# The last copies and stores of a mixture-of-experts kernel: result banks change engines, the last one leaves in two pieces

## The chip, the cores and the metric

The kernel runs on one core of a Trainium2 chip (trn2). Times are device microseconds of one execution; the time of a kernel is the median of several runs. PE is TensorE, ACT is ScalarE, DVE is VectorE, POOL is GpSimd, SP is SyncE, which here does nothing but issue DMAs and wait for them. PSUM banks hold 128x512 numbers of 32 bits.

## What is computed

The input x is 32 sequences of 32 rows with 256 numbers each. A matrix picked by an index mixes the 32 rows of a sequence; the result goes through a layer of eight experts, of which each token uses two, and one shared expert; the input is added at the end.

```python
w = weights[conditions]
xf = einsum('bct,bcd->bdt', x, w).reshape(-1, 256)        # 1024 tokens
scores = sigmoid(xf @ gate_w.T)
_, sel = top_k(scores + expert_bias, 2)
for e in range(8):
    h = silu(rin @ w1[e].T) * (rin @ w3[e].T)
    out_sorted += m * (h @ w2[e].T)
shared = silu(xf @ sw1.T) * (xf @ sw3.T) @ sw2.T
return x + routed + shared
```

## The kernel before

The 1024 tokens lie along the free axis in two groups of 512 (`GT`), and the 256 channels of the result in two halves of 128 (`KT`, index m). Each (m, g) has a PSUM bank of its own for the whole kernel, `out_ps[m][g]`; here they are called bank 00, 10, 01 and 11 (m first, then g). Into them all experts and the shared one are summed, and the residual is added there too.

Every engine has its own program, written out by hand, and they meet by semaphores. Experts that serve tokens run in turns, two steps per turn (one for each group). A step of TensorE is twelve matmuls up (into `a_ps`, `b_ps`) and six down (L599, into `out_ps`). VectorE makes `sa`, `sb` and `hidden`; ScalarE makes `silu` and rounds `hidden` to `hid_hi` (L318); VectorE then makes the remainder `hid_lo` (L447). The matmuls of a step down need both halves.

After the last turn only the down matmuls of two steps are left, first group 0, then group 1. Their order is made so that bank 0g is finished two matmuls ahead of bank 1g; each finished bank raises the semaphore `summed` by one. Then come four copies of a whole bank to `result` in SBUF: ScalarE copies the banks of m = 0 (00 and 01, L377 and L378), VectorE those of m = 1 (10 and 11, L523 and L524). SyncE stores each as it is ready (L249), in the order 00, 10, 01, 11, and waits for all four to land. A store moves 128 rows of 2 KB.

On VectorE the last `hid_lo` stands just ahead of its first copy; on ScalarE the last `hid_hi` stands there, which VectorE's `hid_lo` waits for.

Of the kernel before, what the change touches and what calls it, by code (L numbers as in the profile page):

```python
# [39 lines left out]
KT = DIM // P  # L40
TOKENS = BATCH * CH
TILES = TOKENS // P
PER_TILE = P // CH
GROUPS = 2
GT = TOKENS // GROUPS
# [7 lines left out]
KEY_BASE = float(2 ** 23)  # L53
HBUFS = 4
WARM_UP = 30


def adaln_ffn_kernel(nc, x, index, cond_w, bias, gate, weights, residual, scratch, out):
    with ExitStack() as ctx:
        def sb(name, shape, dt=F32):  # L60
            return ctx.enter_context(nc.sbuf_tensor(name, shape, dt))

        def psum(name, shape):
            return ctx.enter_context(nc.psum_tensor(name, shape, F32))

        def sem(name):
            return ctx.enter_context(nc.semaphore(name))
# [51 lines left out]
        result = sb("result", [P, KT, TOKENS])  # L119
# [6 lines left out]
        out_ps = [[psum(f"out_ps{m}{g}", [P, GT]) for g in range(GROUPS)] for m in range(KT)]  # L126
# [50 lines left out]
        summed = sem("summed")  # L177
# [5 lines left out]
        result_ready = [sem(f"result_ready{m}") for m in range(KT)]  # L183
        out_stored = sem("out_stored")
# [3 lines left out]
        def pairs_to_run(engine):  # L188
            engine.wait_ge(order_ready, 2)
            return engine.value_load(pairs[0:1, 0:1], min_val=1, max_val=PAIRS)  # L190
# [9 lines left out]
        def expert_of(engine, turn):  # L200

            engine.wait_ge(order_ready, 1)
            at = turn - 1
            cell = order[0:1, at:at + 1] if isinstance(at, int) else order[0:1, bass.ds(at, 1)]
            return engine.value_load(cell, min_val=0, max_val=EXPERTS - 1)
# [7 lines left out]
        @block.sync  # L213
        def _(sp):
            sp.dma_start(index_sb[:], index).then_inc(index_loaded, 16)
            sp.dma_start(x_in[:, 0:GTILES, :], x[:, 0:GTILES, :]).then_inc(x_loaded[0], 16)

            sp.wait_ge(gather_started, 1)
            sp.dma_start(x_in[:, GTILES:TILES, :], x[:, GTILES:TILES, :]).then_inc(x_loaded[1], 16)
            sp.dma_start(gate_in[:], gate).then_inc(gate_loaded, 16)  # L220
            sp.dma_start(bias_sb[:], bias.partition_broadcast(P)).then_inc(gate_loaded, 16)
            sp.dma_start(w_in[:, 0, :], weights[:, 0, :]).then_inc(shared_loaded, 16)
            for e in (1, 1 + PAIRS):
                sp.dma_start(w_in[:, e:e + PAIRS, :], weights[:, e:e + PAIRS, :]).then_inc(routed_loaded, 16)
            sp.dma_start(residual_sb[:], residual).then_inc(residual_loaded, 16)
            sp.wait_ge(chosen_t_ready, 1)
            sp.dma_start(scratch, chosen_t[:]).then_inc(scale_written, 16)

            rows = scratch.rearrange("(e t) c -> e (t c)", e=EXPERTS)

            def load_scale(turn, cell, loaded):
                e = expert_of(sp, turn)
                sp.dma_start(scale[:, cell, :], rows[bass.ds(e, 1), :].to_broadcast([P, TOKENS])).then_inc(loaded, 16)

            sp.wait_ge(scale_written, 16)
            load_scale(1, 0, first_scale_loaded)
            load_scale(2, 1, scale_loaded)
            running = pairs_to_run(sp)

            def load_scales(i):  # L240
                sp.wait_ge(scale_loaded, i * 32 - 16)
                for turn in (i * 2 + 1, i * 2 + 2):
                    load_scale(turn, turn - 1, scale_loaded)

            further_pairs(sp, running, load_scales)
            for g in range(GROUPS):
                for m in range(KT):
                    sp.wait_ge(result_ready[m], g + 1)
                    sp.dma_start(out[:, m, g * GT:(g + 1) * GT],  # L249
                                 result[:, m, g * GT:(g + 1) * GT]).then_inc(out_stored, 16)  # L250
            sp.wait_ge(out_stored, 16 * GROUPS * KT)

        @block.gpsimd
        def _(pool):
# [45 lines left out]
        @block.scalar  # L300
        def _(act):
            def w13_high(slot, source):
                for which in range(2):
                    part = slice(which * W1, (which + 1) * W1)
                    act.copy(w13_hi[slot][:, part], w_in[:, source, part]).then_inc(w13_hi_ready, 1)  # L305

            def w2_high(slot, source):
                act.copy(w2_hi[slot][:], w_in[:, source, W13:WCOLS]).then_inc(w2_hi_ready, 1)  # L308

            def silu_step(n, k):  # L310
                act.wait_ge(sa_ready, n - 1)
                act.wait_ge(hidden_ready, n - 1)
                act.activation(silu[k % 2][:], sa[k % 2][:], ACT.Silu).then_inc(silu_ready, 1)  # L313

            def high_step(n, k):

                act.wait_ge(hidden_ready, n + 1)
                act.copy(hid_hi[k % HBUFS][:], hidden[k % 2][:]).then_inc(hid_hi_ready, 1)  # L318


            act.wait_ge(warm_zeroed, 1)
            act.activation(warm_out[:], warm[:, 0:1], ACT.Sigmoid).then_inc(sigmoid_loaded, 1)

            act.wait_ge(diag_zeroed, 1)
            act.wait_ge(cond_turned_ready, 1)
            act.copy(diag_block(0, 3), turned[:, 0:GTILES, :, 3]).then_inc(diag_ready[0], 1)
            for j in (2, 3):
                act.copy(diag_block(1, j), turned[:, GTILES:TILES, :, j]).then_inc(diag_ready[1], 1)
            act.wait_ge(gate_loaded, 32)
            act.wait_ge(gate_zeroed, 1)  # L330
            act.copy(gate_split[:, :, 0:EXPERTS], gate_in[:]).then_inc(gate_hi_ready, 1)
            act.wait_ge(shared_loaded, 16)
            w13_high(0, 0)
            w2_high(0, 0)

            for g in range(GROUPS):
                for m in range(KT):
                    act.wait_ge(mixed_ready, g * KT + m + 1)
                    act.copy(xt_hi[:, m, g * GT:(g + 1) * GT], out_ps[m][g][:]).then_inc(xt_hi_ready, 1)
            for g in range(GROUPS):  # L340
                act.wait_ge(logit_done, g + 1)
                act.copy(logit_t[:, g * GT:(g + 1) * GT], logit_ps[g][0:2 * EXPERTS, :]).then_inc(logit_t_ready, 1)
            act.wait_ge(logit_ready, 1)
            act.activation(score[:], logit[:], ACT.Sigmoid).then_inc(score_ready, 1)

            act.wait_ge(ab_ready, 1)
            act.activation(silu[0][:], a_ps[0][:], ACT.Silu).then_inc(silu_ready, 1)
            high_step(0, 0)
            act.wait_ge(ab_ready, 3)
            act.activation(silu[1][:], a_ps[1][:], ACT.Silu).then_inc(silu_ready, 1)  # L350
            act.wait_ge(routed_loaded, 32)
            w13_high(1, bass.ds(expert_of(act, 1) + 1, 1))
            high_step(1, 1)
            running = pairs_to_run(act)

            def pair(turn):


                first, then, next_ = (expert_of(act, turn + k) for k in range(3))
                n = turn * 2  # L360
                silu_step(n, 2)
                w13_high(0, bass.ds(then + 1, 1))
                high_step(n, 2)
                w2_high(1, bass.ds(first + 1, 1))
                silu_step(n + 1, 3)
                high_step(n + 1, 3)
                silu_step(n + 2, 4)
                w13_high(1, bass.ds(next_ + 1, 1))
                high_step(n + 2, 4)
                w2_high(0, bass.ds(then + 1, 1))  # L370
                silu_step(n + 3, 5)
                high_step(n + 3, 5)

            pair(1)
            further_pairs(act, running, lambda i: pair(i * 2 + 1))
            for g in range(GROUPS):
                act.wait_ge(summed, running * 8 + (2 * g + 1))  # L377
                act.copy(result[:, 0, g * GT:(g + 1) * GT], out_ps[0][g][:]).then_inc(result_ready[0], 1)  # L378

        @block.vector  # L380
        def _(dve):
# [128 lines left out]
            running = pairs_to_run(dve)  # L510
# [8 lines left out]
            pair(0)  # L519
            further_pairs(dve, running, pair)  # L520

            for g in range(GROUPS):
                dve.wait_ge(summed, running * 8 + (2 * g + 2))  # L523
                dve.tensor_copy(result[:, 1, g * GT:(g + 1) * GT], out_ps[1][g][:]).then_inc(result_ready[1], 1)  # L524

        @block.tensor
        def _(pe):
            pe.wait_ge(warm_zeroed, 1)
            for _ in range(WARM_UP):
                pe.matmul(a_ps[0][:], warm[:, 0:P], warm[:], start=True, stop=True)  # L530
# [166 lines left out]
```

## Time and profile before

| | before |
|---|---|
| median of 3 runs | 65.17 us (65.0 to 65.25) |
| profiled execution, its own time | 64.68 us |
| its span, first to last instruction | 62.9 us |
| TensorE busy | 57.1 us, 91% |
| VectorE busy | 40.4 us, 64% |
| ScalarE busy | 26.6 us, 42% |
| four stores of the result | 256 KB each, 2.5 us from issue to landing (median) |

The profile is of one execution. The span leaves out what lies ahead of the first instruction and behind the last, some 1.8 us here. A busy share is a mean over the whole span and says nothing of the last microseconds, in which TensorE has ended.

### The profile page before, as it was taken

The numbers are of one execution on the slowest core, as the hardware profiler recorded it, in microseconds if no ns is written. First come the engines' busy times: TensorE is split into PE (matmuls) and PEld (weight loads), VectorE is DVE, ScalarE is ACT, GpSimd is POOL, SyncE is SP. The second block draws the span as 40 slices with busy tenths as digits, with TensorE's granted clock in tenths as the row PEclk, the third lists the DMA queues.
The fourth block names the chain that finished last, engine by engine and source line by source line (L and its number), as shares of the span: only waits on it lengthen the run. The fifth ranks groups of instructions, "written<-read, shape, count | busy, mean of one in ns | idle before, by whom it ended". The sixth has DMA issues, their size and how long they took to land.

```text
span 62.9 us, 905 instructions
## 1 busy us (share of the span) xinstructions
PE 57.1 (91%) x261; PEld 42.3 (67%) x261; DVE 40.4 (64%) x83; ACT 26.6 (42%) x53; POOL 15.8 (25%) x29
## 2 busy tenths in 40 slices
PE   2999995999999999999999999999999999999600
PEld 0334435997688575888887788887888888887200
DVE  3500498285059795945999999869397584886500
ACT  5400019966357248000881647137641265407300
POOL 1370000930000005300393066400940038400000
PEclk9999999999999999999999999999999999999998
DMA  0478799999980000388209740000000000000592
GB/s 0 115 258 289 138 412 414 430 414 446 396 360 16 0 8 13 94 245 211 117 16 274 195 193 0 0 0 0 10 5 0 0 0 10 0 0 0 224 361 82
DMA packets 2486, 9.03 MB, mean 144 GB/s; under 512 B 592, under 2 KB 656, under 8 KB 2096
## 3 DMA queue, kind: packets, MB, share of 16 engines
q1 hardware_dynamic: 2432, 8.83, 39.2%
q0 software_dynamic: 48, 0.13, 0.9%
q8 instruction: 3, 0.05, 0.3%
q14 instruction: 3, 0.02, 0.1%
HBM read 7.88 MB, written 1.08 MB: 142 GB/s over the span
## 4 chain that ended last, share of the span: by engine, by line
PE 78%; DMA 10%; DVE 5%; issue 1%
PE a_ps L576 23%; PE out_ps L599 22%; PE b_ps L576 22%; DMA cond_rows<-cond_w,index_sb 7%; PE out_ps L538 6%; DVE cond_turned L386 3%; DMA index_sb<-index 3%; PE a_ps L548 1%; PE b_ps L548 1%; DVE cond_diag L390 1%; DVE result L524 1%; PE out_ps L610 1%; PE out_ps L620 0%; PE out_ps L625 0%
## 5 line engine op out<-in xcount | busy, mean ns | idle before, releaser
L277 POOL TENSOR_TENSOR w_lo<-w_in,w_hi 128x256 fp32r<-128x256 f32 x12 | 9.7, 829 | 34.8 <-ACT w_hi L305 34.8
L318 ACT CAST hid_hi<-hidden 128x512 fp32r<-128x512 f32 x10 | 6.2, 621 | 10.3 <-DVE hidden L503 8.8
L530 PE MATMUL a_ps<-warm 128*128 128x512 bf16 x30 | 8.2, 442 | 1.2 <-DVE warm L382 1.2
L447 DVE TENSOR_TENSOR hid_lo<-hidden,hid_hi 128x512 fp32r<-128x512 f32 x10 | 7.9, 793 | 2.1 <-ACT hid_hi L318 2.1
L313 ACT ACTIVATE silu<-sa 128x512 f32<-128x512 f32 x8 | 5.1, 633 | 9.7 <-DVE sa L496 9.7
L496 DVE TENSOR_TENSOR sa<-a_ps,scale 128x512 f32<-128x512 f32 x8 | 5.5, 686 | 4.8 <-PE a_ps L576 3.2
L576 PE MATMUL a_ps<-xt_hi,w_hi 128*128 128x512 f32 x20 | 8.0, 398 | 0.1
L576 PE MATMUL b_ps<-xt_hi,w_hi 128*128 128x512 f32 x20 | 7.9, 397 | 0.0
L599 PE MATMUL out_ps<-hid_hi,w_hi 128*128 128x512 f32 x20 | 7.9, 396 | 0.0
L599 PE MATMUL out_ps<-hid_hi,w_lo 128*128 128x512 f32 x20 | 7.9, 396 | 0.0
L576 PE MATMUL b_ps<-xt_lo,w_hi 128*128 128x512 f32 x20 | 7.9, 395 | 0.0
L576 PE MATMUL a_ps<-xt_lo,w_hi 128*128 128x512 f32 x20 | 7.8, 392 | 0.0
L530 PEld LDWEIGHTS a_ps<-warm 128*128 128x128 bf16 x30 | 3.3, 112 | 5.7 <-issue 2.1
L503 DVE TENSOR_TENSOR hidden<-silu,sb 128x512 f32<-128x512 f32 x8 | 6.3, 782 | 0.8
L599 PE MATMUL out_ps<-hid_lo,w_hi 128*128 128x512 f32 x20 | 6.7, 400 | 0.0
L576 PE MATMUL a_ps<-xt_hi,w_lo 128*128 128x512 f32 x20 | 6.5, 398 | 0.0
L576 PE MATMUL b_ps<-xt_hi,w_lo 128*128 128x512 f32 x20 | 6.2, 391 | 0.0
L500 DVE TENSOR_TENSOR sb<-b_ps,scale 128x512 f32<-128x512 f32 x8 | 5.5, 683 | 0.1
L386 DVE STREAM_TRANSPOSE cond_turned<-cond_rows 32x1024 f32<-32x1024 f32 x1 | 1.9, 1947 | 4.7 <-DMA cond_rows<-cond_w,index_sb 4.7
L576 PEld LDWEIGHTS a_ps<-xt_hi,w_hi 128*128 128x128 f32 x20 | 3.8, 188 | 1.4 <-issue 0.5
L305 ACT CAST w_hi<-w_in 128x256 fp32r (+1 forms) x12 | 4.2, 398 | 1.0 <-DVE order L470 1.0
L282 POOL TENSOR_TENSOR w_lo<-w_in,w_hi 128x256 fp32r<-128x256 f32 x5 | 4.2, 847 | 1.3 <-ACT w_hi L308 1.1
(80 smaller groups left out, 74.6 us busy)
## 6 DMA issues: line engine op xcount, KB each, us to landing
w_in<-weights SPq DMA_DIRECT2D x2, 1536.0 KB, 8.7
scale<-scratch SPq DMA_DIRECT2D x4, 512.0 KB, 4.7
x_in<-x SPq DMA_DIRECT2D x2, 512.0 KB, 4.0
residual_sb<-residual SPq DMA_DIRECT2D x1, 1024.0 KB, 12.2
out<-result SPq DMA_DIRECT2D x4, 256.0 KB, 2.5
w_in<-weights SPq DMA_DIRECT2D x1, 384.0 KB, 4.1
scratch<-chosen_t SPq DMA_DIRECT2D x1, 32.0 KB, 1.8
index_sb<-index SPq DMA_DIRECT2D x1, 0.1 KB, 1.6
```

The costliest lines, as they stand in the source:

```text
L277: pool.tensor_tensor(w13_lo[slot][:, part], w_in[:, source, part], w13_hi[slot][:, part].bitcast(F32), ALU.subtract).then_inc(w13_lo_ready, 1)
L282: pool.tensor_tensor(w2_lo[slot][:], w_in[:, source, W13:WCOLS], w2_hi[slot][:].bitcast(F32), ALU.subtract).then_inc(w2_lo_ready, 1)
L305: act.copy(w13_hi[slot][:, part], w_in[:, source, part]).then_inc(w13_hi_ready, 1)
L313: act.activation(silu[k % 2][:], sa[k % 2][:], ACT.Silu).then_inc(silu_ready, 1)
L318: act.copy(hid_hi[k % HBUFS][:], hidden[k % 2][:]).then_inc(hid_hi_ready, 1)
L447: dve.tensor_tensor(hid_lo[k % HBUFS][:], hidden[k % 2][:], hid_hi[k % HBUFS][:].bitcast(F32), ALU.subtract).then_inc(hid_lo_ready, 1)
L496: dve.tensor_tensor(sa[k % 2][:], a_ps[k % 2][:], span, ALU.mult).then_inc(sa_ready, 1)
L500: dve.tensor_tensor(sbb[k % 2][:], b_ps[k % 2][:], span, ALU.mult).then_inc(sb_ready, 1)
L503: dve.tensor_tensor(hidden[k % 2][:], silu[k % 2][:], sbb[k % 2][:], ALU.mult).then_inc(hidden_ready, 1)
L530: pe.matmul(a_ps[0][:], warm[:, 0:P], warm[:], start=True, stop=True)
L576: last = pe.matmul(bank[:], wv[slot][:, col:col + HID], xv[:, m, g * GT:(g + 1) * GT], start=(i == 0), stop=(i == len(passes) - 1))
L599: last = pe.matmul(out_ps[m][g][:], wv[slot][:, m * P:(m + 1) * P], hv[k % HBUFS][:], start=first and i in (0, 2), stop=final and hv is hi ...
```

## The change

The copies change engines: VectorE takes the banks of m = 0 (00, then 01), ScalarE those of m = 1 (10, then 11). Bank 11 is copied in two pieces of 256 columns. SyncE stores 00, 10, 01 and the first piece of 11; the second piece is stored by ScalarE itself, which waits for its own copy first. SyncE waits for five stores.

```diff
+FIRST_GROUP, SECOND_GROUP = slice(0, GT), slice(GT, TOKENS)
+LAST = (slice(GT, GT + GT // 2), slice(GT + GT // 2, TOKENS))
...
-            for g in range(GROUPS):
-                for m in range(KT):
-                    sp.wait_ge(result_ready[m], g + 1)
-                    sp.dma_start(out[:, m, g * GT:(g + 1) * GT],
-                                 result[:, m, g * GT:(g + 1) * GT]).then_inc(out_stored, 16)
-            sp.wait_ge(out_stored, 16 * GROUPS * KT)
+            for m, i, part in ((0, 1, FIRST_GROUP), (1, 1, FIRST_GROUP), (0, 2, SECOND_GROUP), (1, 2, LAST[0])):
+                sp.wait_ge(result_ready[m], i)
+                sp.dma_start(out[:, m, part], result[:, m, part]).then_inc(out_stored, 16)
+            sp.wait_ge(out_stored, 16 * 5)
...
-            for g in range(GROUPS):
-                act.wait_ge(summed, running * 8 + (2 * g + 1))
-                act.copy(result[:, 0, g * GT:(g + 1) * GT], out_ps[0][g][:]).then_inc(result_ready[0], 1)
+            act.wait_ge(summed, running * 8 + 2)
+            act.copy(result[:, 1, FIRST_GROUP], out_ps[1][0][:]).then_inc(result_ready[1], 1)
+            act.wait_ge(summed, running * 8 + 4)
+            for part in LAST:
+                act.copy(result[:, 1, part], out_ps[1][1][:, part.start - GT:part.stop - GT]).then_inc(result_ready[1], 1)
+            act.wait_ge(result_ready[1], 3)
+            act.dma_start(out[:, 1, LAST[1]], result[:, 1, LAST[1]]).then_inc(out_stored, 16)
...
-            for g in range(GROUPS):
-                dve.wait_ge(summed, running * 8 + (2 * g + 2))
-                dve.tensor_copy(result[:, 1, g * GT:(g + 1) * GT], out_ps[1][g][:]).then_inc(result_ready[1], 1)
+            for g, part in enumerate((FIRST_GROUP, SECOND_GROUP)):
+                dve.wait_ge(summed, running * 8 + (2 * g + 1))
+                dve.tensor_copy(result[:, 0, part], out_ps[0][g][:]).then_inc(result_ready[0], 1)
```

The end of VectorE's program before, with the numbers of the buffers in the names (`out_ps10` is bank 10) and the semaphores that each instruction waits for:

```order
L503 TENSOR_TENSOR hidden1<-silu1,sb1 128x512 [waits sb_ready,silu_ready]
L447 TENSOR_TENSOR hid_lo1<-hidden1,hid_hi1 128x512 [waits hid_hi_ready]
L195 UNCONDITIONAL_BRANCH
L523 ISA
L524 COPY result<-out_ps10 128x512 [waits summed]
L523 REGISTER_ALU
L524 COPY result<-out_ps11 128x512 [waits summed]
```

The same place on VectorE with the change:

```order
L508 TENSOR_TENSOR hidden1<-silu1,sb1 128x512 [waits sb_ready,silu_ready]
L452 TENSOR_TENSOR hid_lo1<-hidden1,hid_hi1 128x512 [waits hid_hi_ready]
L198 UNCONDITIONAL_BRANCH
L528 ISA
L529 COPY result<-out_ps00 128x512 [waits summed]
L528 REGISTER_ALU
L529 COPY result<-out_ps01 128x512 [waits summed]
```

The copy behind `hid_lo` is now that of bank 00, the first to be finished and the first to be stored. The end of ScalarE's program before:

```order
L318 CAST hid_hi1<-hidden1 128x512 [waits hidden_ready]
L195 UNCONDITIONAL_BRANCH
L377 ISA
L378 COPY result<-out_ps00 128x512 [waits summed]
L377 REGISTER_ALU
L378 COPY result<-out_ps01 128x512 [waits summed]
```

The same place on ScalarE with the change:

```order
L319 CAST hid_hi1<-hidden1 128x512 [waits hidden_ready]
L198 UNCONDITIONAL_BRANCH
L377 ISA
L378 COPY result<-out_ps10 128x512 [waits summed]
L379 REGISTER_ALU
L381 COPY result<-out_ps11 128x256 [waits summed]
L381 COPY result<-out_ps11 128x256
L383 DMA out<-result 128x256 [waits result_ready1]
```

ScalarE has three copies in place of two, and a DMA to issue behind them. Nothing else moves on any engine.

## Rows read from the trace of the kernel before

**Rows 1.** Chain of waits, from 50 us to the end: start, us, what.

```profile
7 pieces in order of time: start us, us, what
54.95 4.23 PE out_ps L599 x18
59.17 0.02 issue
59.20 0.69 DVE result L524
```

**Rows 2.** Timeline of all engines from 53 us on: start, us, engine, line, operation.

```profile
56.51 0.62 ACT L318 CAST hid_hi<-hidden 128x512 fp32r<-128x512 f32 x1 [1.54 <-DVE hidden L503]
...
56.90 0.39 PE L599 MATMUL out_ps<-hid_lo,w_hi 128*128 128x512 f32 x1
...
57.16 0.69 DVE L447 TENSOR_TENSOR hid_lo<-hidden,hid_hi 128x512 fp32r<-128x512 f32 x1 [0.69 <-ACT hid_hi L318]
57.33 0.59 ACT L378 COPY result<-out_ps 128x512 f32<-128x512 f32 x1 [0.20 <-PE out_ps L599]
57.36 0.40 PE L599 MATMUL out_ps<-hid_lo,w_hi 128*128 128x512 f32 x1
...
57.80 0.69 DVE L524 COPY result<-out_ps 128x512 f32<-128x512 f32 x1
...
58.30 0.39 PE L599 MATMUL out_ps<-hid_lo,w_hi 128*128 128x512 f32 x1
...
58.73 0.59 ACT L378 COPY result<-out_ps 128x512 f32<-128x512 f32 x1 [0.81 <-PE out_ps L599]
58.76 0.40 PE L599 MATMUL out_ps<-hid_lo,w_hi 128*128 128x512 f32 x1
59.20 0.69 DVE L524 COPY result<-out_ps 128x512 f32<-128x512 f32 x1 [0.71 <-PE out_ps L599]
```

**Rows 3.** SyncE's stores in short windows: start, us, count; us to landing; final wait.

```profile
57.94 0.35 SPq L249 DMA_DIRECT2D out<-result  x1
...
57.94 0.92 SPq L249 DMA_DIRECT2D out<-result  x2
...
59.34 0.33 SPq L249 DMA_DIRECT2D out<-result  x1
...
59.91 0.33 SPq L249 DMA_DIRECT2D out<-result  x1
...
L249 SPq DMA_DIRECT2D out<-result x4: 332/341/352, 57.9 to 59.9; - x4
...
out<-result SPq DMA_DIRECT2D x1, 256.0 KB, 2.3
...
out<-result SPq DMA_DIRECT2D x1, 256.0 KB, 2.6
...
SPq L59 <- DMA out<-result: 2.2, 1, 2.2
```

**Rows 4.** Busy time by window; the last columns are PEclk, DMA share, GB/s.

```profile
57.90:58.80 0.90, 0.90 (x6) 0.68 (x4) 0.59 (x1) 0.09 (x2) 0.00 (x0) 1.00 0.01 2
58.80:61.70 2.90, 0.36 (x2) 0.00 (x0) 0.69 (x1) 0.51 (x1) 0.00 (x0) 1.00 1.00 359
61.70:62.90 1.20, 0.00 (x0) 0.00 (x0) 0.00 (x0) 0.00 (x0) 0.00 (x0) 0.81 0.02 5
```

**Rows 5.** Timeline, VectorE, two instructions behind each other.

```profile
53.61 0.69 DVE L496 TENSOR_TENSOR sa<-a_ps,scale 128x512 f32<-128x512 f32 x1 [1.04 <-PE a_ps L576]
...
54.22 0.78 DVE L447 TENSOR_TENSOR hid_lo<-hidden,hid_hi 128x512 fp32r<-128x512 f32 x1
```

**Rows 6.** Groups of instructions, ScalarE, shapes apart: busy us, mean ns.

```profile
L305 ACT CAST w_hi<-w_in 128x256 fp32r x10 | 3.5, 397 | 1.0 <-DVE order L470 1.0
L308 ACT CAST w_hi<-w_in 128x256 fp32r x4 | 1.6, 402 | 0.0
```

**Rows 7.** Timeline, SyncE, three issues behind each other.

```profile
3.64 0.33 SPq L219 DMA_DIRECT2D x_in<-x  x1
4.01 0.43 SPq L220 DMA_DIRECT2D gate_in<-gate  x1
4.48 1.20 SPq L221 DMA_DIRECT2D bias_sb<-bias  x1
```

**Rows 8.** DMA queues, 57 to 63 us, then 23.4 to 23.9 us.

```profile
DMA packets 576, 1.05 MB, mean 175 GB/s; under 512 B 64, under 2 KB 64, under 8 KB 576
...
q1 hardware_dynamic: 576, 1.05, 48.7%
...
DMA packets 80, 0.03 MB, mean 66 GB/s; under 512 B 16, under 2 KB 80, under 8 KB 80
...
q1 hardware_dynamic: 80, 0.03, 27.3%
```

## The prediction

> **What bounds the kernel now.** I read three views in this order: the chain that ended last, the timeline of the last six microseconds, and the busy share of the DMA engines over the same stretch. The chain says that TensorE works without a gap until 59.17 and that a VectorE copy ends it [rows 1]; so up to there only TensorE could be shortened, and the change leaves every matmul, and every instruction ahead of the last copies, as it is. The whole question is the 3.7 us after it, from 59.2 to the span's end at 62.9, of which the chain shows only the copy.
>
> In that stretch four stores of 256 KB leave the core. The timeline gives when each could start: the four result banks are finished by matmuls that end at 57.29 (bank 00: 56.90 + 0.39), 57.76 (bank 10), 58.69 (bank 01) and 59.16 (bank 11) [rows 2]. Each copy starts 0.04 us behind its bank and takes 0.59 us on ScalarE or 0.69 us on VectorE [rows 2]. SyncE issues the stores at 57.94, 58.52 (58.86 less 0.34), 59.34 and 59.91, each within 0.03 us of the end of its copy; the first lands 2.3 us after its issue, the last 2.6, at 62.5, and the span ends 0.4 us later [rows 3].
>
> At first sight this is a chain of last matmul, last copy, last store. The windows say otherwise: from 58.80 to 61.70 all 16 DMA engines are busy at a share of 1.00 and move 359 GB/s, and outside that window hardly anything moves [rows 4]. 2.90 us at 359 GB/s is 1.04 MB, the whole output. So the stores are one unbroken stream. It begins 0.86 us after the first issue (58.80 less 57.94), and every later store is already in the queue when the engines get to it: the second is there at 58.52 + 0.86 = 59.38, the first's quarter of the stream (0.725 us) ends at 59.53; the third is there at 60.20, wanted at 60.25; the fourth at 60.77, wanted at 60.98. **The end is thus set by when the first store is issued, plus 2.90 us of stream**, not by the last copy; the last store was 0.2 us early. This agrees with the landings: 2.3 us for the first, with nothing ahead of it, 2.6 us for the last.
>
> **Part 1: the banks change engines. +0.58 us.** Bank 00 was copied by ScalarE, idle at that moment: start 57.33, end 57.92, store at 57.94 [rows 2, 3]. It now falls to VectorE. VectorE's order is kept, and ahead of the copy stands the last hid_lo, which starts at 57.16 and takes 0.69 us; it can't be passed, nor start earlier, since it waits for ScalarE's hid_hi [rows 2]. VectorE instructions with nothing to wait for have started 0.61 us apart (53.61 and 54.22) [rows 5], so the copy starts between 57.77 and 57.85, where hid_lo ends; I take 57.80, where VectorE's copy of bank 10 started in this very place. It ends at 58.49 and the store is issued at 58.52. ScalarE, for its part, now waits for bank 10 and is done at 57.80 + 0.59 = 58.39, but SyncE issues in order and waits for bank 00 first, so this buys nothing. The first store moves from 57.94 to 58.52: +0.58 (0.55 to 0.63).
>
> What of this is absorbed? Only idle time of the DMA engines could absorb it, and there is at most 0.05 to 0.2 us between the stores' arrival and the moment they are wanted, all of it on the early side; a share of 1.00 has no gap to give back. The stream would start at 59.38.
>
> **Part 2: bank 01 on VectorE. 0.** Its matmul ends at 58.69, VectorE is free at 58.49; copy 58.73 to 59.42, issue 59.45 against 59.34. The store is there at 60.31, wanted at 59.38 + 2 x 0.725 = 60.83. Hidden by 0.5 us. Were that cover gone, it would cost 0.1.
>
> **Part 3: bank 11 in two pieces on ScalarE. 0.** Half a bank has no row; the nearest are ScalarE's 128x256 casts, 0.40 us, and half of the whole copy, 0.29 [rows 2, 6]. I take 0.40, since the shape is the same. Pieces end at 59.60 and 60.00. SyncE issues the first behind the store of bank 01; issues have stood 0.37 us apart (3.64 and 4.01) [rows 7], so at 59.82, and it is there at 60.68, wanted at 61.56. Hidden by 0.9 us.
>
> **Part 4: ScalarE issues the last piece. 0.** At 60.02, there at 60.88; the engines have finished the seven eighths ahead of it at 59.38 + 2.54 = 61.92. Cover: 1.04 us. No DMA in the trace is issued by ScalarE. Bounds: an issue like SyncE's 0.33, and like its dearest, 1.20 for the bias [rows 3, 7], so 0.87 more at most, still under the cover. Nothing is queued behind it on ScalarE. ScalarE's added wait is for its own copy.
>
> **Part 5: smaller packets. +0.12 us.** A row of the last bank leaves as two packets of 1 KB in place of one of 2 KB; 128 rows over 16 engines makes 8 more packets per engine. Of the four stores the page of the stretch has 576 packets (512 with data, 64 small), 48.7% of 16 x 6 us, so 46.8 us in all, some 91 ns for a data packet; the store of scratch has 64 packets of 512 B and 16 small ones in 27.3% of 16 x 0.5 us = 2.18 us, at most 34 ns each [rows 8]. A third of the way from 34 to 91 gives 53 ns for 1 KB. 8 x (2 x 53 - 91) = 120 ns. Bounds: 0, if only bytes count (not below it, since the bytes stay the same); 8 x 34 = 270 ns, if every packet more costs what one of 512 B costs.
>
> **Sum.** 0.58 + 0.12 = +0.70 us. The profiled execution took 64.68 us (span 62.9), so it would become 65.38, its span 63.6. That execution lies 0.5 us under the median of the three runs; the difference carries over: 65.17 + 0.70 = **65.87 us**, 1.1% slower. With its bounds (0.55 to 0.90), and 0.15 for the runs' own spread, 65.6 to 66.2. A measurement of this kernel can tell about 0.5%, 0.33 us, from no change.
>
> **Rival 1, the end follows the last issue: no change.** The last store would land a fixed time behind its issue whatever stands ahead. ScalarE's issue at 60.02 plus 2.3 to 2.6 us gives 62.3 to 62.6, against 62.5 now: -0.2 to +0.1, a time of 65.0 to 65.3. For it: all four landings lie within 0.3 us of each other [rows 3]. Against it: the share of 1.00, and that the last landing is the longest.
>
> A rule of the Trainium skill takes this side. In "DMA: Bandwidth & Descriptors", section "Anatomy of one DMA", a DMA costs about 2.0 us plus its bytes over 436 GB/s, fitted on another issuing path than this kernel's; by it the last store before would land at 59.91 + 2.0 + 0.6 = 62.5, just where it does, and the last piece after at 60.02 + 2.0 + 0.3 = 62.3, a gain of 0.2 in place of a loss of 0.70. The trace agrees with it in the last store and for the first (2.3 us) gives less than its 2.6.
>
> **Rival 2, the short pieces pay: faster.** This is rival 1 with both halves at half price: ScalarE's pieces take 0.29 each, so the last issue comes at 59.81, and a piece of 128 KB lands 0.36 us (an eighth of the stream) earlier than a whole store's 2.3. It lands at 61.75, -0.76 us, 64.4; with the 0.40 of the casts, -0.55, 64.6. It decides if the engines had time to spare ahead of the last store, or if a second issuer's store runs beside the first's rather than in turn with it. 0.58 us of lost head start must first be made good, and the rows show no spare time [rows 4].
>
> **Rival 3, ScalarE's first store is slow: slower still.** From 1.04 us of extra delay on, each microsecond more adds one to the end. 1.5 us would make +1.2, 66.3. For it only that no row shows such an issue.
>
> **How the numbers follow.** Forecast 0.68, rival 1 0.17, rival 2 0.08, rival 3 0.07. The range of 65.1 to 66.3 holds the forecast with its bounds and most of rival 1, and leaves out rival 2 and the worst of rival 3. Slower by over 0.5% (above 65.50): nearly all of the forecast and rival 3, 0.70. Within 0.5%: rival 1 and the low end of the forecast, 0.21. Faster: rival 2 and a little of rival 1, 0.09.
>
> **What would show it.** The first issue at 58.52 rather than 57.94; the first bytes at 59.4; a share of about 1.00 for some 3.0 us after that, to 62.4; the span 63.6; a landing of the last piece that is longer than 2.6 us, since it queues (from 60.02 to about 63.2). I am wrong if the engines' share falls below 1.00 anywhere in the stream and it still ends by 61.8, if two issuers get more than 359 GB/s together, or if VectorE's copy of bank 00 starts before 57.7.

## The result, and the profile after

| | before | with the change |
|---|---|---|
| median of 6 runs | 65.2 us | 65.88 us |
| ratio, 95% interval | | 1.0108 (1.0073 to 1.0142) |
| profiled execution, its own time | 64.68 us | 65.76 us |
| its span | 62.9 us | 64.0 us |
| end of the last matmul | 59.16 us | 59.55 us |
| from there to the end of the span (tail) | 3.7 us | 4.4 us |

The change makes the kernel 1.1% slower: +0.68 us by the medians, forecast +0.70. One of the six runs with the change fell in a slower state (67.01 us); the medians hold all runs, the ratio and its interval leave that one out. The two profiled spans differ by more, 1.1 us, and 0.4 us of that lies ahead of what was changed: the last matmul itself ends 0.39 us later. The profiled execution before was a quick one, 0.5 us under its median; that with the change lies 0.1 us under its own. What makes the early program differ by tenths from profile to profile isn't shown: VectorE waited 2.0 us for the first rows of `scale` here and 1.6 before, but in a second profile of the change it waited 1.0 us and the last matmul still ended at 59.47. So in all that follows times are read from the end of the last matmul, and the tail behind it is what is compared.

The timeline of the profile after, the last copies of all engines and the last matmuls; columns as in [rows 2]:

```profile
57.55 0.69 DVE L452 TENSOR_TENSOR hid_lo<-hidden,hid_hi 128x512 fp32r<-128x512 f32 x1 [0.69 <-ACT hid_hi L319]
...
58.16 0.68 DVE L529 COPY result<-out_ps 128x512 f32<-128x512 f32 x1
58.19 0.59 ACT L378 COPY result<-out_ps 128x512 f32<-128x512 f32 x1 [0.67 <-PE out_ps L604]
...
59.12 0.69 DVE L529 COPY result<-out_ps 128x512 f32<-128x512 f32 x1 [0.28 <-PE out_ps L604]
59.15 0.40 PE L604 MATMUL out_ps<-hid_lo,w_hi 128*128 128x512 f32 x1
59.59 0.65 ACT L381 COPY result<-out_ps 128x256 f32<-128x256 f32 x2 [0.81 <-PE out_ps L604]
```

VectorE's copy of bank 00 starts 0.61 us behind the start of its `hid_lo`, as forecast, and ends at 58.84. In [rows 2] ScalarE's copy of this bank ended 1.24 us ahead of the end of the last matmul (57.92 against 59.16); here it ends 0.71 ahead.

The stores of the profile after, from the timeline of SyncE and ScalarE and from the DMA issues (us to landing at the end), as in [rows 3]:

```profile
58.87 0.36 SPq L251 DMA_DIRECT2D out<-result  x1
...
60.24 0.45 SPq L251 DMA_DIRECT2D out<-result  x1
60.26 0.38 ACTq L383 DMA_DIRECT2D out<-result  x1
...
out<-result SPq DMA_DIRECT2D x1, 256.0 KB, 2.3
...
out<-result SPq DMA_DIRECT2D x1, 128.0 KB, 3.0
out<-result ACTq DMA_DIRECT2D x1, 128.0 KB, 3.3
```

The first issue stands 0.68 us ahead of the last matmul's end, in [rows 3] 1.22 us: **0.54 us of head start are gone**. The first store still lands in 2.3 us. The two last pieces have half of the bytes each and take 3.0 and 3.3 us where the whole last store took 2.6: they have to wait for the engines. All stores count on one semaphore, and landings are put down to issues in their order, so which of the two took 3.3 us can't be told from these rows.

The DMA queues tell the order. SyncE's stores are in q1, ScalarE's piece is alone in q10; packets, MB, share of 16 engines, from 61.8 to 62.2 us and then from 62.5 to 62.8:

```profile
q10 hardware_dynamic: 94, 0.10, 76.2%
q1 hardware_dynamic: 40, 0.04, 30.1%
...
q1 hardware_dynamic: 65, 0.05, 52.5%
q10 hardware_dynamic: 5, 0.00, 1.7%
```

So ScalarE's piece, which was issued last, did not stand behind all of SyncE's: most of it was moved ahead of SyncE's last packets, and SyncE's queue was the last one to be empty.

The windows of the profile after, columns as in [rows 4]:

```profile
58.90:59.70 0.80, 0.65 (x3) 0.19 (x1) 0.58 (x1) 0.11 (x1) 0.00 (x0) 1.00 0.00 0
59.70:62.70 3.00, 0.00 (x0) 0.00 (x0) 0.11 (x1) 0.53 (x2) 0.00 (x0) 1.00 1.00 348
62.70:63.97 1.27, 0.00 (x0) 0.00 (x0) 0.00 (x0) 0.00 (x0) 0.00 (x0) 1.00 0.02 4
```

Again nothing before, a share of 1.00, and little behind. The stream is 3.0 us long at 348 GB/s, in [rows 4] 2.9 at 359. It starts 0.83 us behind the first issue, before 0.86, and behind it come 1.27 us, before 1.20. The tail is longer by 0.54 us of start, less 0.03, and 0.1 us of stream, and 0.07 us behind the stream: 0.68 us.

### The profile page after: what moved, and what is told of

It is laid out like the page before. It is cut to its first block, busy times and chain, and to the rows that moved or that the text cites. A ratio compares the mean times of both kernels' runs of the same rounds, so it can differ in the third digit from the quotient of the medians.

```text
span 64.0 us, 907 instructions
## 1 busy us (share of the span) xinstructions
PE 58.2 (91%) x261; PEld 42.6 (67%) x261; DVE 40.4 (63%) x83; ACT 26.7 (42%) x54; POOL 15.8 (25%) x29
## 4 chain that ended last, share of the span: by engine, by line
PE 91%; ACT 1%; issue 1%; DVE 0%
PE a_ps L581 23%; PE out_ps L604 22%; PE b_ps L581 22%; PE a_ps L535 14%; PE out_ps L543 6%; PE b_ps L553 1%; PE a_ps L553 1%; ACT result L381 1%; PE out_ps L615 1%; DVE warm L387 0%; PE out_ps L625 0%; PE out_ps L630 0%
## 5 line engine op out<-in xcount | busy, mean ns | idle before, releaser
L278 POOL TENSOR_TENSOR w_lo<-w_in,w_hi 128x256 fp32r<-128x256 f32 x12 | 9.7, 828 | 35.0 <-ACT w_hi L306 35.0
L535 PE MATMUL a_ps<-warm 128*128 128x512 bf16 x30 | 9.2, 483 | 1.2 <-DVE warm L387 1.2
L604 PEld LDWEIGHTS out_ps<-hid_hi,w_hi 128*128 128x128 f32 x20 | 3.8, 188 | 1.3 <-issue 0.3
```

The source lines that it names most:

```text
L278: pool.tensor_tensor(w13_lo[slot][:, part], w_in[:, source, part], w13_hi[slot][:, part].bitcast(F32), ALU.subtract).then_inc(w13_lo_ready, 1)
L604: last = pe.matmul(out_ps[m][g][:], wv[slot][:, m * P:(m + 1) * P], hv[k % HBUFS][:], start=first and i in (0, 2), stop=final and hv is hi ...
```

## The experiments

The forecast rests on one theory, here the **stream theory**: the end is the first store's issue, plus 0.86 us, plus the bytes at what the engines move. Its main rival is the **last-issue theory**: the end is a fixed time behind the last issue. A third possibility is that something in the parts costs by itself (the copies on the other engine, ScalarE as an issuer). "Same" below is at the 0.5% that can be told.

### The whole change again

> The whole change again, beside its single parts on the same chip. Stream theory (the end is the first store's issue, plus 0.86 us, plus the bytes at about 360 GB/s): +0.68 us over before, ratio 1.0105. Last-issue theory (the end is a fixed time behind the last issue): as the first measurement was +0.68, it needs another cause in the last piece, since its issue comes only 0.1 to 0.3 us later.

Measured: 65.9 us against 65.13, ratio 1.0101 (1.0063 to 1.0139). The last-issue theory has no cause for this: the last issue, 60.26 in the profile above, is 0.71 us behind the last matmul, before it was 0.75.

### The engines swapped, nothing else

```diff
-                act.wait_ge(summed, running * 8 + (2 * g + 1))
-                act.copy(result[:, 0, ...], out_ps[0][g][:]).then_inc(result_ready[0], 1)
+                act.wait_ge(summed, running * 8 + (2 * g + 2))
+                act.copy(result[:, 1, ...], out_ps[1][g][:]).then_inc(result_ready[1], 1)
...
-                dve.wait_ge(summed, running * 8 + (2 * g + 2))
-                dve.tensor_copy(result[:, 1, ...], out_ps[1][g][:]).then_inc(result_ready[1], 1)
+                dve.wait_ge(summed, running * 8 + (2 * g + 1))
+                dve.tensor_copy(result[:, 0, ...], out_ps[0][g][:]).then_inc(result_ready[0], 1)
```

> Only the engines are swapped (VectorE 00 and 01, ScalarE 10 and 11); the last bank is copied and stored whole, all stores by SyncE. Stream theory: the first issue moves from 57.94 to 58.52 by the clock of the profile before, so +0.58 us, and the stream stays 2.90 us long. Last-issue theory: ScalarE's whole copy of bank 11 ends at 59.79 in place of VectorE's 59.89, so -0.1 us.

Measured: 65.75 us against 65.13, ratio 1.0094 (1.0057 to 1.0131), so +0.6 us. Its chain of waits gives the last matmul's end (59.61), the timeline the four issues (the last one at 60.29), its windows the stream:

```profile
59.61 0.02 issue
59.64 0.58 ACT result L378
```

```profile
58.92 1.82 SPq L249 DMA_DIRECT2D out<-result  x4
```

```profile
59.75:62.65 2.90, 0.00 (x0) 0.00 (x0) 0.11 (x1) 0.47 (x1) 0.00 (x0) 0.96 1.01 360
```

The last copy indeed ends sooner, 0.61 us behind the last matmul in place of 0.73, and it gains nothing. The stream is as long as before and begins 0.14 us behind the last matmul; in [rows 4] it began 0.36 us ahead of it (58.80 against 59.16). The last-issue theory had -0.1 us; it falls for whole stores.

### The last bank split, nothing else

The lines of VectorE and ScalarE against the kernel before; SyncE's stores are those of the change.

```diff
-            for g in range(GROUPS):
-                dve.wait_ge(summed, running * 8 + (2 * g + 2))
-                dve.tensor_copy(result[:, 1, g * GT:(g + 1) * GT], out_ps[1][g][:]).then_inc(result_ready[1], 1)
+            dve.wait_ge(summed, running * 8 + 2)
+            dve.tensor_copy(result[:, 1, FIRST_GROUP], out_ps[1][0][:]).then_inc(result_ready[1], 1)
+            dve.wait_ge(summed, running * 8 + 4)
+            for part in LAST:
+                dve.tensor_copy(result[:, 1, part],
+                                out_ps[1][1][:, part.start - GT:part.stop - GT]).then_inc(result_ready[1], 1)
...
+            act.wait_ge(result_ready[1], 3)
+            act.dma_start(out[:, 1, LAST[1]], result[:, 1, LAST[1]]).then_inc(out_stored, 16)
```

> Only the last bank is split: the engines copy the banks that they copied before, VectorE copies bank 11 in two pieces, SyncE stores the first, ScalarE the second. Stream theory: the first issue stays at 57.94, the stream gets 8 more packets per engine, so +0.12 us (0 to 0.27). Last-issue theory: the last issue at about 59.95 against 59.91 and half the bytes behind it, so -0.3 us. A slow first store of ScalarE would show here too, as +0.3 or more.

Measured: 65.28 us against 65.13, ratio 1.0006 (0.9973 to 1.0038): same. Windows of this kernel, its issues, and the landing of its last piece:

```profile
59.25:62.25 3.00, 0.38 (x2) 0.00 (x0) 0.76 (x2) 0.53 (x1) 0.00 (x0) 1.00 0.99 349
```

```profile
58.41 2.23 SPq L251 DMA_DIRECT2D out<-result  x4
60.45 0.38 ACTq L381 DMA_DIRECT2D out<-result  x1
...
out<-result ACTq DMA_DIRECT2D x1, 128.0 KB, 2.6
```

With the old engines and the split the stream starts 0.39 us ahead of the last matmul's end (59.64), as in [rows 4] (0.36), and is 3.0 us long. So the split lengthens the stream by 0.1 us and gives nothing that can be measured, and ScalarE's first store is no slower than others: its issue took 0.38 us. The -0.3 us of the last-issue theory lies outside the interval, whose lower end is -0.18 us.

### All stores issued by SyncE

Against the kernel with the change:

```diff
-            for m, i, part in (..., (1, 2, LAST[0])):
+            for m, i, part in (..., (1, 2, LAST[0]), (1, 3, LAST[1])):
...
-            act.wait_ge(result_ready[1], 3)
-            act.dma_start(out[:, 1, LAST[1]], result[:, 1, LAST[1]]).then_inc(out_stored, 16)
```

> The change with the last piece stored by SyncE, so nothing is issued by ScalarE. Stream theory: the piece is issued at about 60.2 in place of 60.02 and waits in the queue anyway, so the same as the whole change, within 0.1 us. If ScalarE's issue or a second ring costs or gives time, it differs from the whole change: last-issue theory +0.2 us over it.

Measured: 65.86 us against 65.13, ratio 1.0101 (1.0069 to 1.0132); the whole change had 1.0101. Who issues the last piece makes no difference that can be measured.

### Only the first store late

```diff
-            for g in range(GROUPS):
-                for m in range(KT):
+            for m, g in ((1, 0), (0, 0), (0, 1), (1, 1)):
```

> The kernel before with the copies untouched; SyncE alone changes: it stores bank 10 first and then bank 00, so the first issue has to wait for VectorE's copy (58.52 in place of 57.94), and the last two stores are issued when they were. Stream theory: +0.58 us, as for the swap of engines alone. Rival (the swap costs something in the copies or on the engines, or the end follows the last issue): 0.

Measured: 65.83 us against 64.98, ratio 1.0102 (1.0055 to 1.015). By the ratio that is +0.7 us, by the medians +0.85; the tail is 64.1 - 59.90 = 4.2 us against 3.7. No copy is touched here, and the last two stores have the order that they had. The loss is at least that of the swap, so nothing is left that the copies would have to cost by their engine. The first and the last issue of this kernel, and its windows:

```profile
59.24 0.36 SPq L248 DMA_DIRECT2D out<-result  x1
...
60.64 0.42 SPq L248 DMA_DIRECT2D out<-result  x1
```

```profile
60.10:63.00 2.90, 0.00 (x0) 0.00 (x0) 0.51 (x1) 0.00 (x0) 0.00 (x0) 1.00 1.00 359
```

The window begins 0.2 us behind the last matmul's end (59.90) and is the stream of [rows 4], only later. The first issue is 0.66 us ahead of the last matmul's end in place of 1.22. The last issue is 0.74 us behind it, before 0.75: it stood still while the end moved.

### The first store later still

```diff
-            for g in range(GROUPS):
-                for m in range(KT):
+            for m, g in ((0, 1), (0, 0), (1, 0), (1, 1)):
```

> The kernel before with SyncE alone changed: it stores bank 01 first, then 00, 10 and 11, so nothing leaves before ScalarE's second copy is done. First issue 59.34 in place of 57.94 by the clock of the profile before, the last one about 60.45 in place of 59.91 (three more issues of 0.37 us). Stream theory: the end moves with the first issue, +1.4 us, tail behind the last matmul 5.1 us against 3.7. Last-issue theory: +0.5 us.

Measured: 66.49 us against 65.14, ratio 1.0224 (1.0168 to 1.028), +1.35 us by the medians. Chain, timeline and windows of this kernel:

```profile
59.53 0.02 issue
59.55 0.69 DVE result L523
```

```profile
59.70 1.82 SPq L248 DMA_DIRECT2D out<-result  x4
```

```profile
60.60:63.50 2.90, 0.00 (x0) 0.00 (x0) 0.00 (x0) 0.00 (x0) 0.00 (x0) 0.95 0.99 355
```

The first issue is 0.17 us behind the last matmul's end in place of 1.22 ahead: 1.39 us later, for a tail of 64.6 - 59.53 = 5.1 us against 3.7. The four issues take 1.82 us without a pause, so the last one starts at about 61.1, 0.8 us later than before and not the 0.5 that I had worked out; the end moved by 1.4, one for one with the first issue and not with the last.

### Half of the bytes, without and with the swap

Both kernels leave half of each bank unstored, so their output is incomplete.

```diff
-                sp.dma_start(out[:, m, g * GT:(g + 1) * GT],
-                             result[:, m, g * GT:(g + 1) * GT]).then_inc(out_stored, 16)
+                sp.dma_start(out[:, m, g * GT:g * GT + GT // 2],
+                             result[:, m, g * GT:g * GT + GT // 2]).then_inc(out_stored, 16)
```

> The kernel before, but each store moves only the first 256 columns of its bank, so half of the output is never written. Four stores of 128 KB need about 1.6 us of stream in place of 2.9. Stream theory: the engines now wait for the stores, the end is the last issue (59.91) + 0.86 + 0.4 us + the 1.2 us behind the last packet, 62.35 against 62.9: -0.5 us. Last-issue theory: the fixed time stays and only the last store's own bytes shrink, -0.3 us at most.

> The swap of engines alone, again with only half of each bank stored (half of the output is never written). Stream theory: 1.6 us of stream from 59.38 on ends at 60.98, just ahead of the last store's own 60.68 + 0.4, so the head start no longer matters and ScalarE's shorter last copy even gains: the same as the half-byte kernel without the swap, or 0.1 us less. Rival (the swap costs something by itself): +0.6 us over that kernel, as with all bytes.

Measured: 64.36 us without the swap against 64.98, ratio 0.9904 (0.9872 to 0.9937); 64.67 us with it, 0.9932 (0.9904 to 0.9961). Without the swap that is -0.6 us, and at least -0.4: nearer to the -0.5 of the stream theory than to the -0.3 at most of the other. The windows without the swap, over its whole stream:

```profile
59.20:61.40 2.20, 0.39 (x2) 0.00 (x0) 0.69 (x1) 0.54 (x1) 0.00 (x0) 1.00 0.60 210
```

The share is 0.60: now the engines wait for stores. The swap that costs 0.94% with all bytes costs 0.28% with half of them, with some 0.4% to either side by the two intervals. The tails are 62.6 - 59.60 = 3.0 and 63.1 - 60.00 = 3.1 us. The rival's +0.6 us is outside this; whether nothing remains of the swap or some 0.1 to 0.3 us is open, and the small gain that I had expected isn't there.

### Versions meant to gain: group 0 first

If the head start is what counts, the banks of group 0 should be finished earlier. The last three steps down of TensorE can change places: group 0's final one ahead of the previous turn's group 1. ScalarE's last `hid_hi` and VectorE's last `hid_lo` then stand behind the early copies, and within a final step the three matmuls of m = 0 come first.

```diff
-                    passes = passes[0:3] + [(w2_hi, hid_lo, 0)] + passes[3:4] + [(w2_hi, hid_lo, 1)]
+                    passes = passes[0:2] + [(w2_hi, hid_lo, 0)] + passes[2:4] + [(w2_hi, hid_lo, 1)]
...
-            for g in range(GROUPS):
-                down_step(running * 2, n + g, g, 0, final=True)
+            down_step(running * 2, n, 0, 0, final=True)
+            down_step(None, None, 3, 1, ready=n)
+            down_step(running * 2, n + 1, 1, 0, final=True)
```

> A version meant to gain: TensorE finishes banks 00 and 10 ahead of the previous turn's last six down matmuls, so both are copied (ScalarE, VectorE) and stored 1.5 us earlier; bank 01 gets its three matmuls first (finished 0.23 us earlier); VectorE copies 01 and ScalarE 11, all stores whole and by SyncE. Stream theory: the engines are free when bank 01's store comes (issue 59.20, there 60.06); the last two take 1.45 us from there, to 61.52 against 61.70 before: -0.2 us. Last-issue theory: last issue 59.82 against 59.91, -0.1 us. A delay of the last hid_lo on VectorE behind the early copy would cost up to 0.7 us.

Measured: 65.24 us against 64.98, ratio 1.0031 (0.9996 to 1.0066): no gain. The first wait for `scale` was 2.4 us, the last matmul ended at 59.89.

> The early-group version once more. Its tail behind the last matmul was 3.5 us against 3.7, as expected, but its median stood 0.3% over before, and in its profile VectorE had waited 2.4 us for the first scale rows against 1.6 to 2.0 in others. If that wait was chance, the median comes out 0.1 to 0.2 us under before and the wait under 2.0; if the early group causes it, both stay.

Measured: 64.94 us against 65.06, ratio 1.0006 (0.9973 to 1.0039), the first wait for `scale` 1.4 us. In this second profile the last matmul ends at 59.64; its windows, and the last store with its landing:

```profile
57.60:59.10 1.50, 1.50 (x8) 1.18 (x7) 0.81 (x2) 0.02 (x1) 0.00 (x0) 1.00 0.89 336
59.10:60.45 1.35, 0.54 (x3) 0.11 (x1) 0.58 (x1) 0.59 (x1) 0.00 (x0) 1.00 0.04 15
60.45:61.95 1.50, 0.00 (x0) 0.00 (x0) 0.00 (x0) 0.00 (x0) 0.00 (x0) 1.00 0.93 348
```

```profile
60.29 0.33 SPq L250 DMA_DIRECT2D out<-result  x1
...
out<-result SPq DMA_DIRECT2D x1, 256.0 KB, 2.5
```

One stream has become two, with 1.35 us between them in which the engines do next to nothing. The tail is 3.5 us in both profiles, 0.2 under before, as expected. By the 0.86 us of [rows 3] and [rows 4] the second stream begins when bank 01's store is there, so the end now hangs on that store and the 1.5 us of stream behind it. The last-issue theory had -0.1 us here, too near to tell the two apart.

The same with banks 01 and 11 in two pieces each, the last one stored by ScalarE:

> The early-group version, with banks 01 and 11 each copied and stored in two pieces of 256 columns; SyncE issues all but the last piece, ScalarE that one. Here the engines are idle when bank 01's first piece comes, so by the stream theory earlier arrival and smaller last stores pay: pieces are there at 59.74, 60.11, 60.45 and 60.75 by the clock of the profile before and take 0.4 us each, end at 61.3 against 61.70: -0.4 us, tail behind the last matmul 3.3 us against 3.7. Last-issue theory in the whole change's reading (splitting brings nothing, as seen so far): the same as the early-group version, tail 3.5.

Measured: 64.96 us against 65.06, ratio 0.9995 (0.9963 to 1.0027): same. The tail is 63.4 - 59.60 = 3.8 us, where I had expected 3.3. A miss, and the timeline shows a part of it:

```profile
59.64 0.65 ACT L385 COPY result<-out_ps 128x256 f32<-128x256 f32 x2 [2.06 <-PE out_ps L619]
```

```profile
59.39 0.81 SPq L250 DMA_DIRECT2D out<-result  x2
...
59.77 0.43 SPq L250 DMA_DIRECT2D out<-result  x1
...
60.24 0.45 SPq L250 DMA_DIRECT2D out<-result  x1
60.31 0.38 ACTq L388 DMA_DIRECT2D out<-result  x1
```

The first piece of bank 11 is copied by about 60.0 and issued at 60.24, since SyncE is busy with the piece before it until 60.20: I had taken 0.33 to 0.37 us for an issue, and the second and third in this row took 0.43 and 0.45. The last issue, 60.31, is no earlier than that of the whole bank in the kernel above (60.29). The last landing comes at 60.31 + 2.4 = 62.7, in the kernel above at 60.29 + 2.5 = 62.8, both 3.1 us behind the last matmul: nothing is gained.

The other 0.3 us of tail lie behind that landing. The closing instructions of the program, here and then in the kernel above:

```profile
L59 ACTq EVENT_SEMAPHORE  x1: 17/17/17, 63.1 to 63.1; - x1
L59 SPq EVENT_SEMAPHORE  x1: 17/17/17, 63.4 to 63.4; - x1
...
L59 SPq EVENT_SEMAPHORE  x1: 17/17/17, 63.1 to 63.1; - x1
```

SyncE's last instruction comes 0.3 us behind those of the other engines. Why is open, and so is whether it does so in every execution.

The last one is the early group with the first store held back, by the edit that had cost 0.6 us in the kernel before:

> The early-group version with bank 10 stored before bank 00, so that the first issue moves back by 0.8 us. In the kernel before, the same edit of SyncE moved it by 0.58 us and cost as much. Here the first two stores are through 0.3 us before bank 01's is there, so by the stream theory the hold costs nothing: tail 3.5 us as in the early-group version, the same time within 0.1 us. If a late first issue costs by itself, +0.6 us or more.

Measured: 64.87 us against 65.14, ratio 0.9948 (0.9913 to 0.9982). First store and windows:

```profile
57.51 0.36 SPq L249 DMA_DIRECT2D out<-result  x1
```

```profile
58.20:59.70 1.50, 1.36 (x6) 0.71 (x4) 0.75 (x2) 0.11 (x1) 0.00 (x0) 1.00 0.90 337
59.70:60.20 0.50, 0.00 (x0) 0.00 (x0) 0.00 (x0) 0.48 (x1) 0.00 (x0) 1.00 0.13 37
```

The first issue moved from 2.84 us ahead of the last matmul's end (56.80 against 59.64) to 2.06 ahead (57.51 against 59.57), 0.8 us later, and the tail did not grow: 63.0 - 59.57 = 3.4 us against 3.5, the same within the 0.1 us to which spans are given. The idle stretch shrank from 1.35 us to about 0.5 and paid for it all. The same edit of SyncE costs the whole delay where the engines have no idle time and nothing where they have some.

By its ratio this is a version faster than both kernels, by 0.5% than before. I would not lean on it: the same program with the two stores in the other order gave 1.0031 and 1.0006, and the stream theory has no gain in holding a store back. What is shown is the tail, 0.2 to 0.3 us shorter in the three profiles with whole stores; whether the total keeps that is open.

## Why the prediction came out right, point by point

- **The bound.** "The end is set by when the first store is issued, plus 2.90 us of stream": shown by the late first store (+0.7 us by the ratio for a head start less by 0.56, copies and last issue untouched) and by the still later one (1.39 us later, tail +1.4). The stream of whole stores was 2.90 us in each. With the spans of the profiles (62.9 before, 63.8 swap, 63.4 split, 64.1 late first store, 64.6 still later, 64.0 with the change), from the first issue to the span's end it is 5.0 us in the kernel before and with the split alone, 4.9 with the swap, the late first store and the still later one, and 5.1 with the change. From the last issue it is 3.0 us before and with the split alone, 3.5 in the three others and 3.7 with the change.
- **The banks change engines, +0.58.** 0.54 us of the first issue's place in the profile; +0.6 us for the swap alone. The copy started 0.61 us behind `hid_lo`; counted from the last matmul that is 57.77, the lower end of the forecast 57.77 to 57.85. That ScalarE's earlier copy of bank 10 (58.78, against VectorE's 58.84) would buy nothing held.
- **Bank 01 on VectorE, the pieces, ScalarE's issue: 0.** The share of 1.00 leaves no gap that they could have made. The pieces took 0.37 us where I had taken 0.40 from the casts; both together took 0.65. ScalarE's issue took 0.38 us, far inside its cover of 1.04 us, and was the same in time as SyncE's. One step under this 0 did not hold, without a cost: the last piece was to wait until the engines had finished the seven eighths ahead of it, and it was served ahead of SyncE's last packets.
- **Smaller packets, +0.12: somewhat over-sized.** The DMA rows of the profile after, from 57 to 64 us, as in [rows 8]:

```profile
q1 hardware_dynamic: 576, 0.92, 37.1%
q10 hardware_dynamic: 144, 0.13, 6.0%
```

  Together that is 43.1% of 16 x 7 us, 48.3 us of packets against 46.8 before: 0.09 us more for each engine. The same two rows of the split alone have 37.1% and 5.5%, which makes 0.06 us. The split alone measured +0.06%, 0.04 us, with an interval that holds 0.12 too. The third of the way from 34 to 91 ns, by which a packet of 1 KB was to take 53 ns, was a guess between two rows; ScalarE's 144 packets, 16 of them small, took 6.7 us, at most 52 ns for each with data.
- **The sum.** +0.70 forecast, +0.68 by the medians. In the profiles the start moved by 0.54 and the packets took 0.09 where 0.58 and 0.12 were forecast, and 0.07 us more lie behind the stream, which had no term. Such differences are below what the runs can tell, so the hit in the second decimal is luck.
- **The rivals.** Rival 1 (the end follows the last issue) had a chance of 0.17: it fails in three ways, for the swap, for the late first store and for the stores from the third on. The rule of the Trainium skill beside it, a fixed 2.0 us plus bytes, gives 2.6 us for the first store, which took 2.3, and 2.3 for the last piece of 128 KB, which took 3.0 to 3.3: for a store that waits for the engines the trace does not agree, and the gain of 0.2 us by that rule stands against a measured loss of 0.68. Another sentence of the same page, "DMA: Bandwidth & Descriptors", section "Issuing engines are not separate DMA queues", says that issuing from several engines saves only the issuer's time; here the runs agree, 1.0101 with ScalarE's issue and 1.0101 without it. Rival 2 (the pieces pay) falls with the split alone. One of its conditions was met, as ScalarE's piece did run beside SyncE's stores, but both together moved 348 GB/s, no more than one issuer's 359, so it gained nothing. Rival 3 (a slow first store of ScalarE) falls with the row of 0.38 us and with a landing of 2.6 us in the split alone.

## What to carry to other kernels

Look at the DMA engines' share in the last microseconds before you shorten the last copy: at 1.00 from the first store on, the end is the first store's issue plus the bytes, and the copy that matters is the first, so it belongs on the engine that is free at that moment, not on the one that is free on average. Here head start was worth its full length while the stream had no gap, and nothing that could be measured in the early group, where it had one. Cutting the last stores in two gained nothing in either place: without a gap the pieces waited for the engines, and with one the issuer was busy when they were ready.

## What was not expected of the hardware

An issue on SyncE takes longer when issues follow each other without a pause: 0.33 to 0.35 us in [rows 3], where each waited for its copy, and 0.43 to 0.45 us in the rows of the version with pieces; the last of four in the profile after took 0.45. This is a part of what the split version of the early group missed.

A piece that ScalarE issued last was moved ahead of SyncE's last packets, and the stream as a whole was no faster for it.

And two executions of one program differ by some tenths ahead of anything that was edited: the last matmul ended at 59.89 in one profile of the early group and at 59.64 in the other, as much as the 0.2 us of tail that the edit won. The first wait for `scale` was 2.4 and 1.4 us in them; whether it is the cause isn't shown.
